# Loading the first weight block in three pieces, contiguous DRAM transfers, and constant dummy matmuls

### Which function is being tuned?

```python
x = x + L0(x, itok_B_0_7)   # base x W0^T, plus 2 * top-2-gated experts of rank 16
x = x + L1(x, itok_B_0_2)   # base x W1^T, plus 0.5 * one labeler's adapter of rank 32

# L0: 1024 tokens, D = 512, 8 experts, rank 16
base = einsum('btd,od->bto', x, W)
logits = einsum('btd,ed->bte', x, Wr) + 5.0 * one_hot(language_ids)
topw, topi = top_k(logits, 2)
gates = sum(one_hot(topi) * softmax(topw)[..., None], axis=-2)
h = einsum('btd,erd->bter', x, A)
y = base + 2.0 * einsum('bter,bte,eor->bto', h, gates, B)

# L1: 5 labelers, rank 32
low = einsum('bsi,bir->bsr', x, lora_A[labeler_index])
y = einsum('bsi,io->bso', x, W) + 0.5 * einsum('bsr,or->bso', low, lora_B_w)
```

### Which lines change?

Block 0 now arrives in three pieces: b (288 right columns and left block 2, 416 columns), l (left blocks 3, 1 and 0, 384 columns) and a (384 right columns), each a tensor of its own in DRAM. Blocks 1 to 3, the tokens and the output are laid out in DRAM so that each full transfer is one contiguous stretch. The transfer of block 2 waits for piece b (before: for all of block 0), that of block 3 for piece l (before: block 1), and the token loads wait for block 1 (before: block 2). The first products follow the pieces' order. The identity is added to block 0 in two instructions instead of one. Each tile of the narrow result is copied from PSUM in two instructions, the 8 logit columns first; the gate waits for these alone. The dummy matmuls read a constant tile of ones that the program's preamble fills, and wait for nothing.

```diff
-            sp.dma_start(lr_raw[:, 0, NEAR + CUT:], lr[:, 0, NEAR + CUT:]).then_inc(first_in, 16)
-            sp.dma_start(lr_raw[:, 0, 0:NEAR + CUT], lr[:, 0, 0:NEAR + CUT]).then_inc(rest_in, 16)
-            sp.dma_start(lr_raw[:, 1, :], lr[:, 1, :]).then_inc(lr_in[1], 16)
-            sp.wait_ge(rest_in, 16)
-            sp.dma_start(lr_raw[:, 2, :], lr[:, 2, :]).then_inc(lr_in[2], 16)
+            sp.dma_start(lr_raw[:, 0, piece_b], lr0b).then_inc(b_in, 16)
+            sp.dma_start(lr_raw[:, 0, piece_l], lr0l).then_inc(l_in, 16)
+            sp.dma_start(lr_raw[:, 0, piece_a], lr0a).then_inc(a_in, 16)
+            sp.dma_start(lr_raw[:, 1, :], lr[0]).then_inc(lr_in[1], 16)
+            sp.wait_ge(b_in, 16)
+            sp.dma_start(lr_raw[:, 2, :], lr[1]).then_inc(lr_in[2], 16)
+            sp.wait_ge(l_in, 16)
+            sp.dma_start(lr_raw[:, 3, :], lr[2]).then_inc(lr_in[3], 16)
             sp.wait_ge(lr_in[1], 16)
-            sp.dma_start(lr_raw[:, 3, :], lr[:, 3, :]).then_inc(lr_in[3], 16)
             sp.dma_start(b0_raw[:, :, :], b0).then_inc(b0_in, 16)
-            sp.wait_ge(lr_in[2], 16)
...
-                    sp.dma_start(xy[:, k, toks(c)], x[:, k, toks(c)]).then_inc(x_in[c][k], 16)
+                    sp.dma_start(xy[:, k, toks(c)], x[c, k]).then_inc(x_in[c][k], 16)
...
-                sp.dma_start(out[:, o, s], xy[:, o, s]).then_inc(stored, 16)
+                sp.dma_start(out[c, o, :, s.start - c * N:s.stop - c * N], xy[:, o, s]).then_inc(stored, 16)
...
-                act.activation(hb[:, t, :], h_bank(t)[:, 0:NW], ACT.Copy).then_inc(hb_ok, 1)
+                act.activation(hb[:, t, logit_cols], h_bank(t)[:, logit_cols], ACT.Copy).then_inc(logit_cols_ok, 1)
+                act.activation(hb[:, t, 0:logit_cols.start], h_bank(t)[:, 0:logit_cols.start], ACT.Copy).then_inc(hb_ok, 1)
...
-            dve.memset(zeros[:, :], 0.0).then_inc(zeros_set, 1)
-            dve.wait_ge(first_in, 16)
+            dve.wait_ge(b_in, 16)
             dve.tensor_copy(r_hi[:, 0, part_b], r_raw(0, part_b)).then_inc(r0_b_hi_ok, 1)
+            l0_lo(2)
             dve.wait_ge(r0_b_hi_ok, 1)
             lo(r_lo[:, 0, part_b], r_raw(0, part_b), r_hi[:, 0, part_b], r0_b_lo_ok)
             dve.wait_ge(ident_set, 2)
-            add_eye(0)
...
+            dve.wait_ge(l_in, 16)
+            add_eye_0(l0_raw(0), l0_eye_ok)
+            dve.wait_ge(a_in, 16)
+            add_eye_0(r_raw(0, slice(0, P)), r0_eye_ok)
+            for j in (3, 1, 0):
+                l0_lo(j)
...
-            pe.wait_ge(zeros_set, 1)
-            z = zeros[:, :].bitcast(mybir.dt.bfloat16)
+            ones = nc.const_aps.tensor(1.0, [P, P], mybir.dt.bfloat16)
             for _ in range(WARMUPS):
-                mm(bank[7].rearrange("p (j t) -> p j t", j=TPC), z, z.unsqueeze(1).to_broadcast([P, TPC, P]), start=True, stop=True)
-
+                mm(bank[7].rearrange("p (j t) -> p j t", j=TPC), ones, ones.unsqueeze(1).to_broadcast([P, TPC, P]), start=True, stop=True)
             for _ in range(SHORT_WARMUPS):
-                mm(bank[7][:, 0:P], z, z, start=True, stop=True)
+                mm(bank[7][:, 0:P], ones, ones, start=True, stop=True)
             pe.wait_ge(r0_b_hi_ok, 1)
-            for n, j in enumerate(far(0)):
-                pe.wait_ge(l0_far_hi_ok, n + 1)
+            pe.wait_ge(l0_hi_ok[2], 1)
+            high_high(part_b, b_bank(2), 2, 0, start=True)
+            pe.wait_ge(l0_lo_ok[2], 1)
+            low_high(part_b, b_bank(2), 2, 0)
+            for j in (3, 1):
+                pe.wait_ge(l0_hi_ok[j], 1)
                 high_high(part_b, b_bank(j), j, 0, start=True)
             pe.wait_ge(r0_b_lo_ok, 1)
-            for j in far(0):
+            for j in (2, 3, 1):
                 high_low(part_b, b_bank(j), j, 0)
...
```

More of the change, by code:

```diff
@@ L16, with build @@
 LABELER_SCALING = 16.0 / 32.0
-def build(nc, x, ids, lr, b0, aw, b1, out):
-    K, T = x.shape[1], x.shape[2]
+def build(nc, x, ids, lr0b, lr0l, lr0a, lr, b0, aw, b1, out):
+    CH, K, _, N = x.shape
+    T = CH * N
     D = K * P
@@ L40, in build @@
     TILES = T // P
-    CH = 2
-    N = T // CH
     TPC = TILES // CH
@@ L85, in build @@
         warm = sb("warm", [P, 1])
-        zeros = sb("zeros", [P, P // 2])
         hb = sb("hb", [P, TILES, NW])
@@ L110, in build @@
         bank = [ps[:, n, :] for n in range(8)]
-        NEAR = 2 * P
-        FAR = D - NEAR
         part_a, part_b = slice(0, CUT), slice(CUT, RW)
@@ L116, in build @@
         low_x_cols, hg_cols, logit_cols = slice(0, LR), slice(LR, LR + ER), slice(LR + ER, NW)
+        piece_b, piece_l, piece_a = slice(CUT, RW + P), slice(RW + P, RW + D), slice(0, CUT)
+        l0_place = {2: 0, 3: 1, 1: 2, 0: 3}
         def r_raw(k, s=slice(0, RW)):
-            base = NEAR if k == 0 else D
+            base = 0 if k == 0 else D
             return lr_raw[:, k, base + s.start:base + s.stop]
@@ L123, in l_raw, with l0_raw @@
             return lr_raw[:, k, s]
-        l0_near, l0_far = lr_raw[:, 0, 0:NEAR], lr_raw[:, 0, NEAR + RW:D + RW]
+        def l0_raw(j):
+            return lr_raw[:, 0, RW + l0_place[j] * P:RW + (l0_place[j] + 1) * P]
         def far(k):
@@ L144, in h_bank @@
             return bank[(7, 5, 6)[t % 3]]
-        first_in, rest_in = sem("first_in"), sem("rest_in")
+        b_in, l_in, a_in = sem("b_in"), sem("l_in"), sem("a_in")
         lr_in = [sem(f"lr_in{k}") for k in range(K)]
@@ L149, in build @@
         x_in = [[sem(f"x_in{c}{k}") for k in range(K)] for c in range(CH)]
-        iota_set, ident_set, zeros_set = sem("iota_set"), sem("ident_set"), sem("zeros_set")
+        iota_set, ident_set = sem("iota_set"), sem("ident_set")
         hot_set, masks_ready, top_exp_set, warmed = sem("hot_set"), sem("masks_ready"), sem("top_exp_set"), sem("warmed")
-        l0_far_hi_ok, l0_near_hi_ok, l0_lo_ok = sem("l0_far_hi_ok"), sem("l0_near_hi_ok"), sem("l0_lo_ok")
+        l0_hi_ok, l0_lo_ok = [sem(f"l0_hi_ok{j}") for j in range(K)], [sem(f"l0_lo_ok{j}") for j in range(K)]
         r0_a_hi_ok, r0_b_hi_ok = sem("r0_a_hi_ok"), sem("r0_b_hi_ok")
@@ L162, in build @@
         b1_hi_ok, b1_lo_ok = sem("b1_hi_ok"), sem("b1_lo_ok")
-        eye_ok = sem("eye_ok")
+        l0_eye_ok, r0_eye_ok, eye_ok = sem("l0_eye_ok"), sem("r0_eye_ok"), sem("eye_ok")
         a_done, b_done = sem("a_done"), sem("b_done")
@@ L166, in build @@
         cd_hi_ok, cd_lo_ok = sem("cd_hi_ok"), sem("cd_lo_ok")
-        h_done, hb_ok = sem("h_done"), sem("hb_ok")
+        h_done, logit_cols_ok, hb_ok = sem("h_done"), sem("logit_cols_ok"), sem("hb_ok")
         logits_ok, top_val_ok, top_idx_ok, gap_ok = sem("logits_ok"), sem("top_val_ok"), sem("top_idx_ok"), sem("gap_ok")
@@ L241, in _ @@
             act.activation(warm[:, :], top_exp[:, 0, 0:1], ACT.Exp).then_inc(warmed, 1)
[L243 to L249, removed]
+            act.wait_ge(b_in, 16)
+            hi(l_hi[:, 0, blk(2)], l0_raw(2), l0_hi_ok[2])
+            act.wait_ge(l_in, 16)
+            hi(l_hi[:, 0, blk(3)], l0_raw(3), l0_hi_ok[3])
+            hi(l_hi[:, 0, blk(1)], l0_raw(1), l0_hi_ok[1])
+            act.wait_ge(l0_eye_ok, 1)
+            hi(l_hi[:, 0, blk(0)], l0_raw(0), l0_hi_ok[0])
+            act.wait_ge(r0_eye_ok, 1)
             hi(r_hi[:, 0, part_a], r_raw(0, part_a), r0_a_hi_ok)
@@ L253, in _ @@
                 hi(l_hi[:, k, pair(far(k))], l_raw(k, pair(far(k))), l_far_hi_ok)
-                act.wait_ge(eye_ok, k + 1)
+                act.wait_ge(eye_ok, k)
                 hi(r_hi[:, k, 0:RW], r_raw(k), r_hi_ok)
@@ L325, in add_eye, with add_eye_0, l0_lo @@
             def add_eye(k):
-                dve.wait_ge(lr_in[k] if k > 0 else rest_in, 16)
+                dve.wait_ge(lr_in[k], 16)
                 blocks = lr_raw[:, k, 0:(D + RW) // P * P].rearrange("p (b c) -> p b c", c=P)
-                both = blocks[:, 0:3:2, :] if k == 0 else blocks[:, k:k + K + 1:K, :]
+                both = blocks[:, k:k + K + 1:K, :]
                 dve.tensor_tensor(both, both, ident[:, :].unsqueeze(1).to_broadcast([P, 2, P]), ALU.add).then_inc(eye_ok, 1)
-            dve.memset(zeros[:, :], 0.0).then_inc(zeros_set, 1)
-            dve.wait_ge(first_in, 16)
+            def add_eye_0(block, ok):
+                dve.tensor_tensor(block, block, ident[:, :], ALU.add).then_inc(ok, 1)
+            def l0_lo(j):
+                dve.wait_ge(l0_hi_ok[j], 1)
+                lo(l_lo[:, 0, blk(j)], l0_raw(j), l_hi[:, 0, blk(j)], l0_lo_ok[j])
+            dve.wait_ge(b_in, 16)
             dve.tensor_copy(r_hi[:, 0, part_b], r_raw(0, part_b)).then_inc(r0_b_hi_ok, 1)
+            l0_lo(2)
             dve.wait_ge(r0_b_hi_ok, 1)
@@ L390, in top_two @@
                 s = slice(c * TPC, (c + 1) * TPC)
-                dve.wait_ge(hb_ok, (c + 1) * TPC)
+                dve.wait_ge(logit_cols_ok, (c + 1) * TPC)
                 dve.tensor_tensor(logits[:, s, :], hb[:, s, logit_cols], lang_bias[:, s, :], ALU.add).then_inc(logits_ok, 1)
@@ L419, in gate @@
```

(34 more changed lines are left out.)

### What does the profiler show before the change?

How to read it: one execution, slowest core, us unless ns; L and a number is a source line. 1 busy time by engine, 2 the same in 40 slices (tenths; PEclk the granted TensorE clock), 3 DMA queues, 4 the chain that set the end, 5 groups by cost and what they waited for, 6 DMA issues and landing times.

```text
span 72.6 us, 1053 instructions
## 1 busy us (share of the span) xinstructions
PE 69.1 (95%) x400; PEld 62.2 (86%) x400; DVE 41.3 (57%) x109; ACT 26.0 (36%) x56; POOL 0.8 (1%) x8
## 2 busy tenths in 40 slices
PE   4999999999999999999999999999999999999960
PEld 1379999999999999999998988888888887889940
DVE  0096865999999800099209899946159960303200
ACT  5277545996896223232252100005050000305020
POOL 4000000000000000000000000000000000000000
PEclk9999999999999999999999999999999999999999
DMA  0898799998100000000000000000009600000942
GB/s 2 281 395 266 248 271 352 376 376 308 34 0 0 0 0 0 0 5 9 0 0 0 0 0 0 0 0 0 0 0 335 243 9 0 0 0 0 351 155 72
DMA packets 3716, 7.42 MB, mean 102 GB/s; under 512 B 544, under 2 KB 800, under 8 KB 3712
## 3 DMA queue, kind: packets, MB, share of 16 engines
q1 hardware_dynamic: 3712, 7.37, 29.3%
HBM read 5.27 MB, written 2.10 MB: 101 GB/s over the span
## 4 chain that ended last, share of the span: by engine, by line
PE 95%; ACT 1%; issue 0%; DVE 0%
PE ps L484 93%; PE ps L516 1%; PE ps L529 1%; ACT xy L301 1%; DVE zeros L331 0%
## 5 line engine op out<-in xcount | busy, mean ns | idle before, releaser
L484 PE MATMUL ps<-x_hi,mn_hi 128*128 128x512 f32 (+1 forms) x36 | 13.5, 375 | 0.0
L484 PE MATMUL ps<-x_hi,mn_lo 128*128 128x512 f32 (+1 forms) x36 | 13.2, 367 | 0.0
L484 PE MATMUL ps<-x_lo,mn_hi 128*128 128x512 f32 (+1 forms) x36 | 13.2, 366 | 0.0
L484 PE MATMUL ps<-mn_lo,x_hi 128*128 128x296 f32 x32 | 9.5, 298 | 0.0
L484 PE MATMUL ps<-mn_hi,x_lo 128*128 128x296 f32 x32 | 9.5, 298 | 0.0
L484 PE MATMUL ps<-mn_hi,x_hi 128*128 128x296 f32 x32 | 9.5, 298 | 0.0
L484 PE MATMUL ps<-r_hi,l_hi 128*128 128x288 f32 (+1 forms) x32 | 7.9, 338 | 0.0
L484 PEld LDWEIGHTS ps<-x_hi,mn_lo 128*128 128x128 f32 x36 | 6.8, 188 | 1.2
L484 PE MATMUL ps<-r_lo,l_hi 128*128 128x288 f32 (+1 forms) x32 | 7.7, 334 | 0.0
L484 PEld LDWEIGHTS ps<-x_lo,mn_hi 128*128 128x128 f32 x36 | 6.8, 189 | 1.0
L484 PEld LDWEIGHTS ps<-x_hi,mn_hi 128*128 128x128 f32 x36 | 6.8, 188 | 1.0
(11 more groups left out here) (77 smaller groups left out, 108.2 us busy)
## 6 DMA issues: line engine op xcount, KB each, us to landing
xy<-in_x SPq DMA_DIRECT2D x8, 256.0 KB, 5.4
out<-xy SPq DMA_DIRECT2D x7, 256.0 KB, 2.4
lr_raw<-in_lr SPq DMA_DIRECT2D x3, 592.0 KB, 4.2
lr_raw<-in_lr SPq DMA_DIRECT2D x1, 320.0 KB, 3.3
lr_raw<-in_lr SPq DMA_DIRECT2D x1, 272.0 KB, 2.9
aw_raw<-in_aw SPq DMA_DIRECT2D x1, 272.0 KB, 5.6
b_raw<-in_b SPq DMA_DIRECT2D x1, 256.0 KB, 5.9
out<-xy SPq DMA_DIRECT2D x2, 128.0 KB, 1.7
```

Source lines behind the costliest of these rows:

```text
L484: return nc.tensor.matmul(to, stationary, moving, start=start, stop=stop)
```

### What were the times without the change?

| | |
|---|---|
| time, median of 3 (lowest to highest) | 74.26 us (74.06 to 74.96) |
| time of the profiled execution | 74.63 us |
| its span in the profile | 72.6 us |
| granted TensorE clock, mean | 1.00 |
| TensorE matmul busy | 69.1 us, 95% of the span |
| VectorE, ScalarE busy | 41.3 us, 26.0 us |
| chain that ended last | PE 95%; ACT 1%; issue 0%; DVE 0% |
| first product of weight block 0 starts at | 4.11 us |
| bytes read and written | 5.27 MB and 2.10 MB |

### What was expected?

The prediction took TensorE to bound the kernel, with only its start able to move. It took 0.2 us for the earlier start and 0.05 us for the stores, 0.25 us in all, off 74.26 us: 74.0 us, range 73.5 to 74.5 us.

### Did it help?

Slower: a run takes 0.55% more time than it did.

The change made the kernel slower: 74.89 us median against 74.34 us for the kernel before, each in 22 executions; the ratio is 1.0055, 95% interval 1.0034 to 1.0075. The forecast was 74.0 us, in a range of 73.5 to 74.5 us.

What follows compares the result with a forecast made beforehand.

Steps and rivals of the forecast that it cites:

- the landing of the last piece: Block 0's third piece: no term in the forecast's sum; its lateness appears only in the slow case of 75.3 us.
- TensorE bounds the kernel and only its start can move: Whole kernel: the last-ending chain is 95% TensorE, products without a hole from 4.11 us, so only the start can move.
- The dummies start 0.17 us sooner without the memset; the first product 0.2 us sooner: Kernel start: dummies begin near 0.82 us instead of 0.99, end 0.17 us sooner; the first product starts 0.2 us earlier.
- The first piece lands 0.16 us sooner, since 64 KB less have to come: Block 0's piece b: 416 columns instead of 544, 64 KB less, worth 0.16 us; cast starts near 3.5 us.
- The rate of 320 KB in 0.81 us: Block 0's loads: 320 KB separated the two old landings by 0.81 us; used to price 64 KB less at 0.16 us.
- "I expect nothing" from earlier loads and from logits copied first: Later loads and logit copies: they shorten only waits of engines that are not the bottleneck, so no gain was expected.
- The fast pace comes as much earlier as the dummies do: TensorE's first products: the rise from 1.2 GHz pace comes about as much earlier as the dummies, moving the train 0.2 us.
- The strongest way to the other side: First products: third piece or extra identity step late, half a microsecond of hole, clock rise slips one microsecond: 75.3 us.
- 0.05 us from the stores: Stores: a further gain of 0.05 us, added to the 0.2 us from the start.

### Why was the prediction wrong?

The forecast was 74.0 us, 0.25 us below the kernel before; measured was 74.89 us against 74.34 us, slower by 0.55%. The main cause is that the first weight block was cut into three transfers issued one behind another by SyncE, and the last of them lands about 1 us later than the whole block did. In the kernel before, the block was in at 4.46 us; in the changed one the third piece landed at 5.5 us, and TensorE stood idle for 1.00 us between two products at 5.3 and 6.4 us. The step of the prediction that failed is the landing of the last piece: its sum puts nothing for it, and it cost 1.00 us. The cut by itself is enough: the kernel before, with nothing changed but its second transfer of 320 KB cut into two of 160 KB, had that block in at 5.71 us, an idle time of 1.07 us, and a ratio of 1.011 (1.007 to 1.015). Taking the cut back takes back most of the loss: the changed kernel with its second and third pieces joined stood at 1.000 (0.997 to 1.003), by the medians at 74.49 against 74.28 us. And with three pieces kept but the third issued by ScalarE, the loss was gone: 0.9957 (0.9915 to 0.9998).

Point by point:

- **TensorE bounds the kernel and only its start can move.** Right for the chain: in the two profiles the last product is late by 0.32 us, all of which arose before 10.5 us. But the device time holds more than the span of the profile, and about 0.2 us were gained there (time less span: 1.79 us in the mean, 1.93 to 2.02 us before), from a cause that no run shows.
- **The dummies start 0.17 us sooner without the memset; the first product 0.2 us sooner.** Right in kind. They start 0.22 us sooner (0.77 and 0.99 us), the first product 0.30 us sooner (3.81 and 4.11 us). Alone, the constant dummies measured 0.999 (0.993 to 1.005), too coarse to show it in the time.
- **The first piece lands 0.16 us sooner, since 64 KB less have to come.** It landed 0.30 us sooner (3.35 and 3.65 us). What was missed is the other end of the same sum. The rate of 320 KB in 0.81 us was taken from transfers of 272 and 320 KB and carried over to pieces of 208, 192 and 192 KB, and the landing of the last piece was put at no cost. This is the step that failed. Between 3 and 4 us the changed kernel moved 199 GB/s where the one before moved 410.
- **"I expect nothing" from earlier loads and from logits copied first.** Right. The earlier loads alone measured 1.000 (0.994 to 1.006), and in the changed kernel with the old holds put back the third piece was as late (5.35 us) and the ratio 1.006. The stretches of products from the gate on last 11.29, 12.24 and 7.96 us in both kernels.
- **The fast pace comes as much earlier as the dummies do.** It is not tied to them. It came earlier by more in this execution and hid 0.62 us of the loss in the profile; with the same dummies and the third piece issued by ScalarE, 288 columns still took 0.24 us from 6.16 to 6.40 us.
- **The strongest way to the other side: the third piece lands late, half a microsecond of hole, and the clock's rise slips by a microsecond, 75.3 us.** This is what happened in its first half, at twice the size: 1.00 us of hole. The rise did not slip in the profiled execution. The prediction named the mechanism and priced it, but put nothing of it into the likeliest case, and its range ended at 74.5 us, below the 75.3 us that it had worked out itself.
- **0.05 us from the stores.** None in the profile: from the start of the last product to the last copy it is 0.31 us in the kernel before (69.83 to 70.14 us) and 0.32 us in the changed one (70.15 to 70.47 us), and the spans end 2.46 us (72.6 - 70.14) and 2.53 us (73.0 - 70.47) after the start of that copy.

Why three transfers are slow is known only in part. It is not the loads that come later: with block 2 held until the third piece was in, that piece came at 5.35 us. It is not the DRAM layout: with the old one it came at 5.83 us. It is not the shorter rows alone (1536 bytes in each partition against 2560): with the third piece issued by ScalarE the rows were the same and the loss was gone. It has to do with what stands in SyncE's line. With the large transfer of block 1 held until 3.17 us, the third piece landed at 4.77 us and the ratio was 1.002 (0.999 to 1.006). With the third piece issued by ScalarE, the whole block was in by about 4.4 us, block 1 at 6.58 us instead of 7.86, the rate 427 GB/s between 3 and 4 us, and the ratio 0.9957 (0.9915 to 0.9998); within the span that is even with the kernel before (medians 72.2 and 72.3 us). SyncE starts an issue every 0.46 us (0.74, 1.18, 1.65, 2.11 us); 192 KB per 0.46 us are 427 GB/s, about the rate at which the kernel before moved data, so pieces of this size leave no stock ahead of the engines, while 320 KB per 0.46 us do. That is an estimate from these numbers, and it is argued, not shown. It does not explain everything: the two-piece version of the changed kernel had its joined transfer of 384 KB in at 5.34 us in its profiled execution, behind a first one of 208 KB, and in the slow stretches the engines were not only short of work but also moved less while busy (312 GB/s at a share of 1.10 between 5 and 6 us, against 410 at 1.05).

The Trainium skill, page "DMA: Bandwidth & Descriptors", section "Issuing engines are not separate DMA queues", says that issuing from several engines saves only the sequencer's time to initiate a transfer, usually small against the transfer. Here moving one of three early transfers to ScalarE raised the rate between 3 and 4 us from 199 to 427 GB/s. If the saved issue time is all of it, the sentence holds, but then that time was not small: an issue took 0.42 us, and 192 KB at 427 GB/s take 0.46 us.

### What carries over to other kernels?

At the start of a kernel, where every engine waits for the first bytes, do not cut a load into smaller transfers on one queue without pricing the landing of the last piece: here a smaller first piece and dummies without a wait brought the first product 0.3 us forward, and the cut behind it put the rest of the block 1 us back. If pieces are wanted, try issuing them from two engines; here the third piece on ScalarE's queue turned a ratio of 1.0055 into 0.996, though within the span even that was no faster than two transfers. And when a profile shows both a hole and a gain, check in other runs whether the gain belongs to the change: here nothing tied the earlier full pace to it.

### What did the runs show of the hardware?

- **One transfer more can halve the DMA rate of a stretch.** The kernel before moved 410 and 434 GB/s from 3 to 4 and 4 to 5 us; with its second transfer cut in two it moved 289 and 188, in one profiled execution of each.
- **When TensorE reaches full pace differs between kernels whose starts are alike.** With the same dummies from about 0.77 us, 288 columns took 0.13 us at 5.16 us in the changed kernel (2.2 columns per ns, so the level of 2.4 GHz), and still 0.24 us (1.2 columns per ns, the level of 1.2 GHz) at 6.16 us with the third piece on ScalarE; the profile's row of granted clock shows full in every slice of both, so the pace is read from the distance of products. The Trainium skill, page "TensorE: Matmul & The Clock Gate", Part 1, says that the number of slow matmuls at a kernel's start varies from run to run. No kernel here has two profiles, so no run here shows that for one kernel; between kernels whose starts are alike it did vary, as said.
- **A late rise hides a late load.** With the third piece at 5.83 us and TensorE slow until about then, the profile counts 0.44 us idle; with it at 5.5 us and TensorE fast by 5.16 us, it counts 0.84 us.
